# A decoder layer with routed experts: the search for the greatest weight spread over six pairs of rows, the split of the weights over nine

## What was changed

`SPLIT_FROM` goes from 4 to 7, and the search takes every second of the 14 slots in each of pairs 1 to 6 instead of all slots of pairs 1 to 3. The 36 pieces of the search have the same size. The split runs over nine pairs, 7 to 15, instead of twelve, in 36 pieces of 1024 columns instead of 48 of 768. Two further sizes follow from the constant: the tiles of `xs_dram` that one pair clears (`CLEARED`) go from 7 to 9, and the number of pairs written out ahead of the loop (`PEEL`) from 5 to 8. The exchange of the greatest values and the scales come at the same distance behind the last piece, now in the first half of pair 6 instead of the second half of pair 3.

```diff
@@ -70,7 +70,7 @@
 MAX_COLS = 1024
 MAX_PIECES = 2 * W_COLS // MAX_COLS
 SPLITS = 4
-SPLIT_FROM = 4
+SPLIT_FROM = 7
 CLEARED = -(-BLOCKS * TILES // (PAIRS - SPLIT_FROM))
 XS_TILES = CLEARED * (PAIRS - SPLIT_FROM)
 SPLIT_COLS = W_COLS // ((PAIRS - SPLIT_FROM) * SPLITS // 2)
@@ -422,7 +422,7 @@
         def slot_of(what, s):
             return SLOTS * s + int(what[-1])
 
-        MAX_AT = [(i, p) for i in (1, 2, 3) for p in range(2 * SLOTS)][:MAX_PIECES]
+        MAX_AT = [(i, p) for i in range(1, SPLIT_FROM) for p in range(0, 2 * SLOTS, 2)][:MAX_PIECES]
 
         def max_piece(i, p):
 
```

## What the kernel has to compute

```python
x = _layernorm(x + _L0_attn_ref(x, ...))          # 16 heads, unit-length q and k, softmax
x = _layernorm(x + _L0_xattn_ref(x, ctx, ...))    # 16 heads, causal
x = _layernorm(x + _L0_ffn_ref(x, ...))

def _L0_ffn_ref(x, gate_w, W1, b1, W2, b2, sW1, sb1, sW2, sb2):
    ...                                            # 2 of 8 experts for each token, weights normalised
    h = gelu(einsum('th,ehf->tef', x_flat, W1) + b1[None])
    y = einsum('tef,efh->teh', h, W2) + b2[None]
    out = einsum('teh,te->th', y, combine)
    return out + gelu(x_flat @ sW1 + sb1) @ sW2 + sb2
```

## The kernel as it stood

| what | value |
|---|---|
| measured, median of 3 runs | 1422.04 us (1415.81 to 1424.21) |
| the profiled execution | 1407.85 us, span 1406.1 us |
| TensorE (PE) busy | 1206.8 us, 86% of the span |
| VectorE (DVE) busy | 973.4 us, 69% |
| ScalarE (ACT) busy | 685.7 us, 49% |
| search of one piece (128x1024), DVE | 36 pieces, median 1209 ns, first at 38.8 us, last at 147.8 us |
| high part of one piece (128x768), ACT | 48 pieces, median 936 ns, first at 172.5 us, last at 624.7 us |
| low part of one piece (128x768), DVE | 48 pieces, median 1010 ns, first at 184.2 us, last at 636.3 us |

### One profiled run, no edit

How to read it: one execution, slowest core, us unless ns; L and a number is a source line. 1 busy time by engine, 2 the same in 40 slices (tenths; PEclk the granted TensorE clock), 3 DMA queues, 4 the chain that set the end, 5 groups by cost and what they waited for, 6 DMA issues and landing times.

```text
span 1406.1 us, 33088 instructions
## 1 busy us (share of the span) xinstructions
PE 1206.8 (86%) x11200; PEld 992.9 (71%) x11201; DVE 973.4 (69%) x2123; ACT 685.7 (49%) x1601; POOL 473.9 (34%) x440
## 2 busy tenths in 40 slices
PE   4687888999899999999677979999999999999760
PEld 2465667677677667667466868989998989897650
DVE  3889777787887878786485546666666666665766
ACT  1345566667666666666343334444444444443332
POOL 4324344444544445552035531112111111112222
PEclk9899999999999999999899999999999999999985
DMA  5566233443334443340578731111111111111346
GB/s 188 168 176 185 71 109 122 135 138 114 104 122 134 134 134 125 111 127 32 189 254 297 242 117 49 42 52 46 41 44 49 42 46 49 45 40 51 122 158 225
DMA packets 105219, 162.78 MB, mean 116 GB/s; under 512 B 10301, under 2 KB 84542, under 8 KB 104896
## 3 DMA queue, kind: packets, MB, share of 16 engines
q1 hardware_dynamic: 93984, 128.27, 29.5%
q10 hardware_dynamic: 4352, 16.78, 3.3%
q0 software_dynamic: 6816, 16.86, 3.3%
HBM read 102.47 MB, written 61.23 MB: 116 GB/s over the span
## 4 chain that ended last, share of the span: by engine, by line
PE 46%; issue 19%; POOL 10%; DVE 10%; DMA 7%; ACT 2%; POOLq 2%; DVEq 1%; SPq 1%; ACTq 0%
PE up_psum L1650 16%; PE down_psum L1657 16%; POOL qk_rn L719 5%; DMA w_piece<-W 4%; PE ps_self L1472 2%; PE ps_cross L1472 2%; POOL xs_dram L793 2%; PE ps_scores L1501 2%; PE xT_psum L1634 2%; PE ps_cross L1481 2%; PE ps_scores L1584 2%; DMA xs<-x_dram 2%; DVE piece_max L1160 1%; DMA xs_dram<-x_ring,row_of 1%; PE ps_self L1466 1%
## 5 line engine op out<-in xcount | busy, mean ns | idle before, releaser
L957 ACT ACTIVATE hid<-up_psum,b_now,unscale 128x256 f32<-128x256 f32 x440 | 224.7, 561 | 352.9 <-PE up_psum L1650 318.3
L1650 PE MATMUL up_psum<-xsT,w 128*128 128x256 f16 x1872 | 255.3, 273 | 0.0
L1657 PE MATMUL down_psum<-w,hid_parts 128*128 x1872 | 255.3, 273 | 0.0
L805 POOL DMA_INDIRECT y_dram<-ys,row_of x78 | 78.1, 1002 | 376.4 <-DVE ys L1400 366.2
L1657 PEld LDWEIGHTS down_psum<-w,hid_parts 128*128 128x128 f16 x1872 | 183.2, 98 | 21.2
L1650 PEld LDWEIGHTS up_psum<-xsT,w 128*128 x1872 | 183.2, 98 | 20.8
L1225 DVE TENSOR_SCALAR hid_parts<-hid,scale 128x512 f16<-128x512 f32 x220 | 108.9, 495 | 122.3 <-ACT hid L957 122.1
L719 POOL TENSOR_TENSOR qk_rn<-qk_ss,minus_half 128x32 f32<-128x32 f32 x32 | 175.7, 5490 | 14.1 <-DVE qk_ss L1077 14.1
L1227 DVE SCALAR_TENSOR_TENSOR hid_parts<-hid,scale,hid_parts 128x512 f16<-128x512 f32 x220 | 167.6, 762 | 16.6
L712 POOL TENSOR_TENSOR rstd<-mv,minus_half 128x1 f32<-128x1 f32 x96 | 57.7, 601 | 344.7 <-DVE mv L1025 344.5
L882 ACT ACTIVATE S<-ps_scores,minus_max 128x128 f32<-128x128 f32 x512 | 135.9, 422 | 2.4 <-DVE minus_max L1108 1.7
(11 more groups left out here) (191 smaller groups left out, 1994.5 us busy)
## 6 DMA issues: line engine op xcount, KB each, us to landing
w_piece<-W SPq DMA_DIRECT2D x36, 512.0 KB, 3.8
w_piece<-W SPq DMA_DIRECT2D x48, 384.0 KB, 3.8
w_parts<-w_split SPq DMA_DIRECT2D x48, 384.0 KB, 3.1
w<-w_parts ACTq DMA_DIRECT2D x16, 1024.0 KB, 6.4
xs_dram<-empty SPq DMA_DIRECT2D x12, 903.0 KB, 5.7
xs<-xs_dram SPq DMA_DIRECT2D x39, 258.0 KB, 2.7
y_in<-y_dram SPq DMA_DIRECT2D x16, 512.0 KB, 6.1
x_in<-x SPq DMA_DIRECT2D x32, 128.0 KB, 2.1
```

What stands on the lines that cost most here:

```text
L805: pool.indirect_dma_start(y_rows, bass.IndirectOffsetOnAxis(row_of[:, TILES * i + t:TILES * i + t + 1], 0), ys[par][:, t, :], None, bounds ...
L957: a = act.activation(hid[b % 2][:, at, :], up_psum[:, b, at * ROWS_OF:(at + 1) * ROWS_OF], ACT.Gelu, bias=b1_now[par][:, m:m + 1], scale=u ...
L1650: t = pe.matmul(up_psum[:, b, at:at + ROWS_OF], w1_of(e, a, c, m), xsT[par][:, x, c, :], start=(k == 0), stop=(k == len(products) - 1))
L1657: d = pe.matmul(down_psum[t][:, 0:DIM], hid_parts[par][:, h, m, t * P:(t + 1) * P], w2_of(e, a, m), start=(m == 0 and k == 0), stop=(m == ...
```

## Measured

New time over old: 1.0222, so slower.

The changed kernel takes 1451.15 us (median of four runs, 1450.04 to 1454.82) against 1420.65 us before: a ratio of 1.0222, 95% interval 1.0184 to 1.0259. It is slower by 30.5 us. The profiled execution took 1450.04 us with a span of 1448.3 us. The profiled execution of before, 1407.85 us, is one of that kernel's fastest, so the two traces differ by 42 us, more than the medians do.

A forecast was written before the change was run, and what follows sets the result against it. The prediction took VectorE to bound steps in pairs 1 to 3 (22.2 us) and TensorE once splits begin (18.6 us). 1422 - 29 + 45 gave about 1438 us, range 1412 to 1456.

The forecast's parts named there:

- 45 us in the nine split pairs: Split pairs 7 to 15: longer wait (3.3 us more) and lower clock (nearly 2 us) lose 5 us a pair, 45 us.
- 29 us in the pairs ahead of them: Pairs 1 to 6: 25 us saved in pairs 1 to 3 and 4 us in pairs 4 to 6, about 29.
- the baseline they were added to: Kernel before the change: the sum started from 1422 us, to which the saving and loss were applied.
- The wait: ScalarE's wait for the load in the step after a split pair's transfers: up to 3.6 us before, about 7 us after.
- the clear's part: Clear ahead of the load in the queue: takes 5.7 us, grows by 9/7, estimated to add 1.6 us.
- The clock: Step after the transfers in each split pair: clock drops as in the earlier 22.5 us step, nearly 2 us lost.
- The first half step of a split pair: First half steps of pairs 7 to 15: no loss counted; only the step waiting behind the clear was lengthened.
- that TensorE hides the searches: Pairs 1 to 6: VectorE falls below TensorE's floor of about 18.6 us, so steps with searches fall to 18.6.
- The exchange of the greatest values: Leaves the last step of pairs 1 to 3, saving 5.3 us, and comes back in pairs 4 to 6 at 23.9.

The follow-up runs named there:

- the clear parted: Changed kernel with seven tiles of the clear issued ahead of the store and load and the other two behind them: 1441.00 us, ratio 1.0157.

## Looking back

### Why the change made the kernel slower

The change was forecast to cost 45 us in the nine split pairs and to save 29 us in the pairs ahead of them, 1438 us in all. It measured 1451.15 us, slower as forecast. The loss came about as forecast, by a later load, a longer wait and a lower clock; the saving came only in part (12.7 of 29 us), as the searches in the steps that TensorE bounds were not hidden. Both terms were mis-sized, and the baseline they were added to did not belong to the trace they were read from.

**Main cause: the load that ScalarE waits for in each split pair lands later, because everything ahead of it in its queue grew.** A split pair is one of the nine in which ScalarE scales pieces of the weights; its queue issues a clear, a store and that load. The wait rose from 3.4 to 6.0 us in the second half step of a pair; that step rose from 19.9 to 25.2 us, and the nine pairs from 346.9 to 401.3 us. With the clear moved behind the load, and nothing else changed, the changed kernel took 1409.4 us, 42 less. Part of the 42 was there before the change: the same move on the kernel before gave 1394.6 us, 25 less. So about half of the slowdown (42 - 25 = 17 us) goes through the clear ahead of the load; 10 us come back when just the two tiles by which the clear grew are issued behind the load (1441.0 us). The other half, 1409.4 - 1394.6 = 14.8 us, stays without it: by the traces 19.5 us lost in the nine pairs, with stores, loads and splits a third larger, less 5.3 us saved in pairs 1 to 6. The two halves make 32 us, the difference to before's median of 1419.2 us in the runs beside these variants. The Trainium skill says on the page "DMA: Bandwidth & Descriptors", section "Queues, rings and completion order", that each DMA engine takes the descriptors of a ring in order. The traces agree: the same load, behind a store alone instead of a clear and a store, left a wait 2.9 us shorter (6.0 to 3.1).

**The wait: forecast 7 us, measured 6.0, with the clear's part too large.** The forecast gave 1.6 us of the growth to the clear and 1.7 to the pieces, the clear's by scaling its 5.7 us from issue to landing by 9/7. With only the clear enlarged, nine tiles for seven in the kernel before, it landed in 6.4 us, not in 7.3; the wait rose by the same 0.7 us (3.4 to 4.1) and the time by 21 us; taking two of the nine tiles out from ahead of the load in the changed kernel took 0.8 us off. The pieces alone, with the clear behind the load in both kernels, added 1.9 us (1.2 to 3.1); how much of it is the longer load and how much the longer store ahead of it, no run parts.

**The clock: forecast nearly 2 us a pair, measured 2.5.** In a second half step of 25.1 us TensorE stood idle for 3.8 us while ScalarE waited, and then its granted clock was 0.50, the lower of its two levels, for several microseconds, and 0.86 over the step. PE's busy time for the same matmuls was 20.3 us instead of 17.7; over the nine pairs the excess was 2.1 to 3.1 us. The step of the kernel before from which the forecast took its 2 us shows 1.4 (19.2 us busy instead of 17.7). So the wait was put too high and the clock too low, and the two nearly cancel: the second half steps of the nine pairs lost 49 us, 45 forecast. The page "TensorE: Matmul & The Clock Gate" of the Trainium skill, section "What's actually happening", calls this a gate of two states, 1.2 and 2.4 GHz, set by how busy the engine has been; the stretch at 0.50 right behind the idle time agrees.

**The first half step of a split pair: forecast unchanged, measured 19.3 instead of 18.6 us.** The forecast looked only at the step that has the clear ahead of its load. The load in the other one follows just a store, but both are a third larger; its wait went from 0.75 to 2.35 us, and over the nine pairs these half steps lost 5.3 us, a term that the forecast put at nothing. It hardly moved with the clear's place (2.3 us), so it is the pieces' own. With that the nine pairs lost 54.4 us by the traces, 45 forecast.

**The step that failed: that TensorE hides the searches.** The forecast took the busy times, VectorE below TensorE's floor of 18.6 us, and set the steps with half the searches to that floor: 29 us saved in pairs 1 to 6. The traces show 12.7 (263.7 to 251.0 us), since these steps took 20.4: pairs 1 to 3 saved 17.2 us instead of 25, and pairs 4 to 6 lost 4.5 instead of saving 4. VectorE had time enough in the step, but a search of 1.21 us stood ahead of work that TensorE waits for. VectorE's timeline of the changed kernel:

```profile
125.62 1.22 DVE L1160 TENSOR_REDUCE piece_max<-w_piece 128x1 f32<-128x1024 f32 x1
126.74 0.69 DVE L1112 COPY PT<-ps_scores 128x512 f32<-128x512 f32 x1
```

and TensorE's:

```profile
127.53 1.08 PE L1481 MATMUL ps_cross<-PT,v 128*32 128x128 f32 x32 [1.82 <-issue]
```

TensorE idles for 1.8 us until the copy behind the search is there; in a half step without a search it idles 0.6 us at this place. Splits stand behind that copy in VectorE's order and cost nothing there: a half step with two splits of 1.28 and 1.41 us, and loads in time, took 18.61 us. With the searches moved to later places the steps took 19.7 and 20.2 us; one of those places is ahead of the same copy, and TensorE's sums still began 1.2 us after ScalarE's half of the copy. That the two last places alone would reach 18.6 us is argued from the chain only, not shown. The exchange of the greatest values came back as forecast, 24.9 us in its new step (23.9 forecast).

**The baseline.** The forecast took the shape of the pairs from one profiled execution, in which two of twelve second half steps had the lower clock. That execution took 1407.85 us with a mean clock of 0.958; the timed runs of the kernel before mostly took 1411 to 1422 us, where the clock is recorded at 0.943 to 0.953. The difference of the traces, 41.7 us, is larger than that of the medians, 30.5, and the slower runs of before had the lower clock; which steps lost it there no trace shows. So that the time came within 13 us of the forecast is in part luck: in the traces the two terms come to 41.7 us, 16 forecast.

### What to carry to other kernels

Where a transfer that nobody waits for soon shares a queue with a load that an engine waits for in the next step, issue the load first: that order alone was worth 25 us in one kernel and 42 in the other. Putting the same bytes into fewer steps makes each step's queue longer, and a wait that was partly hidden then passes through: here 3.4 us of waiting had cost a step 1.3 us, and 2.6 us more of it cost 5.3 more, with the clock that fell. Idle time of an engine tells whether work fits into a step, not whether it is hidden: look at what stands behind it in that engine's order.

### What the hardware showed

A split step's length goes in levels, by the clock: for the same matmuls TensorE was busy 17.7 us at a granted clock of 1.00, 19.2 at 0.92 or 0.93, and 19.8 to 20.8 at 0.86 or 0.87. With the clear parted in the changed kernel, waits of 4.8, 5.0 and 5.25 us gave steps of 21.7, 23.2 and 25.2 us at 1.00, 0.93 and 0.86. The length of the wait does not decide alone: with only the clear enlarged in the kernel before, a wait of 4.2 us gave a step of 22.0 us at 0.92, and one of 4.35 us a step of 20.9 us at 1.00; in the changed kernel with the clear behind the load, one of 3.4 us gave 21.6 us at 0.92, and one of 3.5 us 20.5 us at 1.00. Nor does TensorE's idle time in front of the step's first late matmuls: with 2.9 us of it the clock stayed at 1.00 in the step of 21.7 us, with 1.9 us it fell to 0.92 in the step of 22.0 us. What decides between them stays open.
